# The first unit's x in two halves of tokens, LayerNorm steps and weight sums moved to VectorE, and a new order of all steps

### What is the reference?

```python
def _quantize(w):
    gamma = jnp.mean(jnp.abs(w))
    return jnp.clip(jnp.round(w / (gamma + EPS)), -1.0, 1.0)

def _L0_ffn_ref(x, w1, w2, w3):
    x1 = _bitlinear(x, w1)                 # x @ _quantize(w1).T
    x2 = _bitlinear(x, w2)
    hidden = jax.nn.sigmoid(x1) * x2
    return _bitlinear(hidden, w3)

x = x + 0.5 * _L0_ffn_ref(_layernorm(x), w1, w2, w3)
x = x + _L0_attn_ref(_layernorm(x), ...)   # projection, conv of 4 taps, silu, scan over tokens, gate, projection
x = x + 0.5 * _L0_ffn_ref(_layernorm(x), w1, w2, w3)
```

### What does the change do?

The load of unit 0's x is made in two DMAs of two tiles each, and statistics, aggregation, power, scaling, turning and splitting follow for each half by itself. The addition of epsilon and the shift of these halves are made on VectorE, the shift in one instruction instead of two; the power stays on GpSimd. A front bank now holds both k parts of one half of tokens instead of one k part of all tokens. The sums of |w1| are made on VectorE by a reduction with absolute value; those of |w2| and |w3| stay on ScalarE. The matmuls without use come in ten groups of three: 21 ahead of the first sum as before, and 9 new ones behind the sums of w2, ahead of the first gate. ScalarE's early Tanh, which had been its first step, comes behind the first steps of pass 1. All four lists of ORDER are new; among others, GpSimd's first mask block (bmask.0) goes from the start to the third unit, and two w1 quantizations go behind the split of x.

```diff
-KEEP = (12, 9, 4)
+KEEP = (3,) * 10
 "tensor":
-        keep.0 keep.1 wsum.0.0 wsum.0.1 T.0.0 T.0.1 wsum.1.0 wsum.1.1 gate.0 gate.1 gate.2 wsum.2.0 up.0.0
-        gate.3 gate.4 up.0.1 up.0.2 up.0.3 up.0.4 T.1.0 T.1.1 up.0.5 down.0.0 down.0.1 down.0.2 up.1.0 wnorm.0.0
+        keep.0 keep.1 keep.2 keep.3 keep.4 keep.5 keep.6 wsum.0.0 wsum.0.1 T.0.0 T.0.1 wsum.1.0 wsum.1.1 keep.7
+        keep.8 keep.9 gate.0 gate.1 gate.2 gate.3 up.0.0 gate.4 wsum.2.0 up.0.1 up.0.2 up.0.3 T.1.0 up.0.4 T.1.1
+        up.0.5 down.0.0 wnorm.0.0 down.0.1 down.0.2 T.2.0 T.2.1 up.1.0 up.1.1 up.1.2 down.0.3 down.0.4 down.0.5
...
 "vector":
-        stats.F.0 aggr.F.0 thr.0 mark.0.0 quant.0.0 mark.0.1 quant.0.1 quant.0.2 quant.0.3 quant.0.4 thr.1
-        xlo.0.0 xlo.0.1 mark.1.0 stats.F.1 quant.0.5 quant.1.0 mark.1.1 aggr.F.1 quant.1.1 quant.1.2 hid.0.0
-        thr.2 quant.1.3 quant.1.4 mark.2.0 quant.2.0 hid.0.1 hid.0.2 mark.2.1 quant.1.5 stats.F.2 hid.0.3
+        fstats.0 faggr.0 feps.0 fstats.1 faggr.1 feps.1 fshift.0 abs.0.0 abs.0.1 fshift.1 thr.0 mark.0.0
+        quant.0.0 mark.0.1 quant.0.1 quant.0.2 xlo.0.0 xlo.0.1 thr.1 quant.0.3 mark.1.0 quant.0.4 quant.0.5
+        quant.1.0 mark.1.1 stats.F.1 aggr.F.1 quant.1.1 hid.0.0 quant.1.2 quant.1.3 quant.1.4 hid.0.1 stats.F.2
+        aggr.F.2 thr.2 mark.2.0 hid.0.2 quant.1.5 quant.2.0 stats.F.3 winorm hid.0.3 hid.0.4 aggr.F.3 hid.0.5
...
 "scalar":
-        warm abs.0.0 abs.0.1 apply.F.0 abs.1.0 abs.1.1 xhi.0.0 xhi.0.1 abs.2.0 sig.0.0 sig.0.1 sig.0.2 hhi.0.0
+        fapply.0 fapply.1 abs.1.0 abs.1.1 xhi.0.0 xhi.0.1 sig.0.0 sig.0.1 abs.2.0 sig.0.2 sig.0.3 sig.0.4
...
 "gpsimd":
-        make.0 make.1 make.2 pow.F.0 make.3 make.4 make.5 bmask.0 pow.F.1 hlo.0.0 wimup hlo.0.1 hlo.0.2 xlo.1.0
+        make.0 make.1 make.2 make.3 fpow.0 fpow.1 make.4 make.5 pow.F.1 wimup hlo.0.0 pow.F.2 hlo.0.1 hlo.0.2
...
-        dts.1.0 dts.1.1 hlo.3.1 clear hlo.3.2 hlo.3.3 pow.M.2 hlo.3.4 hlo.3.5 edge.1.0 bmask.2 dts.1.14 pow.M.3
-        edge.1.1 dts.1.17 xnlo.2.0 xnlo.2.1 dts.2.0 dts.2.1 bmask.3 decay.1 edge.2.0 edge.2.1 dts.2.14 dts.2.17
+        dts.1.1 hlo.3.1 hlo.3.2 pow.M.2 hlo.3.3 hlo.3.4 hlo.3.5 edge.1.0 bmask.0 pow.M.3 dts.1.14 xnlo.2.0
+        xnlo.2.1 edge.1.1 dts.1.17 dts.2.0 dts.2.1 bmask.1 bmask.2 edge.2.0 clear edge.2.1 edge.3.0 bmask.3
...
+        def first_stats(dve, h):
+            stats = ln_buf["F"][0]
+            dve.wait_ge(first_x[h], 16)
+            for t in half_tiles(h):
+                ins = nc.vector.bn_stats(stats[:, t, :], X[:, 0, t, :])
+            ins.then_inc(first_ln[h], 1)
+
+        def first_eps(dve, h):
...
+            dve.wait_ge(first_ln[h], 2)
+            nc.vector.tensor_scalar(veps[:, cols], mv[:, cols, 1], LN_EPS, None, ALU.add).then_inc(first_ln[h], 1)
+
+        def first_power(pool, h):
...
+            pool.wait_ge(first_ln[h], 3)
+            nc.gpsimd.tensor_tensor(rstd[:, cols], veps[:, cols], mhalf[:, cols], ALU.pow).then_inc(first_pow[h], 1)
+
+        def first_shift(dve, h):
...
+            dve.wait_ge(first_pow[h], 1)
+            nc.vector.scalar_tensor_tensor(out=shift[:, cols], in0=mv[:, cols, 0], scalar=-1.0, in1=rstd[:, cols],
+                                           op0=ALU.mult, op1=ALU.mult).then_inc(first_shifted[h], 1)
+
+        def first_apply(act, h):
+            _, _, _, rstd, shift = ln_buf["F"]
+            act.wait_ge(first_shifted[h], 1)
+            for t in half_tiles(h):
+                ins = nc.scalar.activation(xnF[:, t, :], X[:, 0, t, :], ACT.Identity, scale=rstd[:, t:t + 1],
+                                           bias=shift[:, t:t + 1])
+            ins.then_inc(first_xn[h], 1)
+
+        def first_high(act, h):
+            front_wait(act, ("T", 0, h))
+            nc.scalar.activation(first_split(0, h), first_turned(h), ACT.Copy, scale=FS).then_inc(xhi_ready, 1)
+
+        def first_low(dve, h):
+            dve.wait_ge(xhi_ready, h + 1)
+            ins = nc.vector.scalar_tensor_tensor(out=first_split(1, h), in0=first_turned(h), scalar=FS,
+                                                 in1=first_split(0, h), op0=ALU.mult, op1=ALU.subtract)
+            front_kept(ins, ("T", 0, h))
...
         def pe_weight_sum(pe, i, k):
 
             parts = KH if i < 2 else 1
-            pe.wait_ge(absd, KH * i + k + 1)
+            if i == 0:
+                pe.wait_ge(w1_abs, k + 1)
+            else:
+                pe.wait_ge(absd, KH * (i - 1) + k + 1)
...
+            if key[0:2] == ("T", 0):
+                pe.wait_ge(first_xn[n], 1)
+                for t in half_tiles(n):
+                    at = (t - n * HT) * P
+                    for k in range(KH):
+                        ins = nc.tensor.transpose(first_turned(n)[:, k, at:at + P], xnF[:, t, k * P:(k + 1) * P], identf[:])
...
+                for h in range(HALVES):
+                    sp.dma_start(X[:, 0, h * HT:(h + 1) * HT], tokens(x_in, 0)[:, h * HT:(h + 1) * HT]).then_inc(first_x[h], 16)
...
-                nc.scalar.activation(ms[0][:], ones[:, 0:1], ACT.Tanh)
+                nc.scalar.activation(warmed[:], ones[:, 0:1], ACT.Tanh)
...
+            def abs_sum(dve, i, k):
+
+                dve.wait_ge(wl[i][k], 16)
+                nc.vector.tensor_reduce(wsum[:, k:k + 1], wst[i][:, k * FF:(k + 1) * FF], mybir.AxisListType.X, ALU.add,
+                                        apply_absolute_value=True).then_inc(w1_abs, 1)
```

More of the change, by code:

```diff
@@ L96 @@
[L96 to L100, removed]
@@ new lines @@
+        skipx.0 bg.0 z.3.0 yst.0 yoff.0 xt.1 z.3.1 xt.2 bg.1 tds.0 diag.0 yst.1 yoff.1 z.3.2 turn.0 bg.2 tds.1
+        skipx.1 diag.1 yoff.2 xt.3 yst.2 out.0 tds.2 turn.1 bg.3 skipx.2 diag.2 out.1 yst.3 yoff.3 z.3.3 turn.2
+        skipx.3 diag.3 T.4.0 out.2 turn.3 T.4.1 out.3 up.4.0 up.4.1 up.4.2 up.4.3 tt.0 down.4.0 tt.1 up.4.4
+        up.4.5 down.4.1 down.4.2 up.5.0 up.5.1 down.4.3 up.5.2 down.4.4 up.5.3 up.5.4 down.4.5 down.5.0 up.5.5
+        down.5.1 down.5.2 down.5.3 down.5.4 down.5.5
@@ L113 @@
[L113 to L117, removed]
@@ L123 @@
[L123 to L127, removed]
@@ new lines @@
+        conv.0.4.2 conv.0.4.3 hid.3.1 hid.3.2 res.2 stats.M.2 aggr.M.2 w.0 xwl.0.0 xwl.0.1 xwl.0.2 xwl.0.3
+        hid.3.3 hid.3.4 dts.1.8 conv.1.0.1 conv.1.0.2 dts.1.9 conv.1.0.3 conv.1.1.1 hid.3.5 conv.1.1.2 dts.1.10
+        conv.1.1.3 conv.1.2.1 conv.1.2.2 conv.1.2.3 res.3 stats.M.3 aggr.M.3 conv.1.3.1 dts.1.11 dts.1.12
+        dts.1.13 conv.1.3.2 conv.1.4.1 conv.1.3.3 dts.1.15 conv.1.4.2 conv.1.4.3 dts.1.16 xnlo.3.0 xnlo.3.1
+        state.0 w.1 xwl.1.2 xwl.1.0 xwl.1.1 xwl.1.3 dts.3.0 conv.2.0.1 dts.3.1 conv.2.0.2 conv.2.1.1 conv.2.2.1
@@ L130 @@
+        conv.3.5.2 conv.3.5.3 xdt.0 state.2 g.0 m.0 xdt.1 t2.0 xdt.2 g.1 s.0 t1.0 y.0 gate.0 t2.1 m.1 t1.1 g.2
+        s.1 ms.0 y.1 t2.2 xdt.3 gate.1 t1.2 m.2 s.2 g.3 ms.1 fin.0 m.3 y.2 fin.1 gate.2 stats.F.4 aggr.F.4 t1.3
+        t2.3 y.3 ms.2 gate.3 xlo.4.0 fin.2 stats.F.5 aggr.F.5 xlo.4.1 ms.3 fin.3 stats.F.6 aggr.F.6 hid.4.0
+        hid.4.1 hid.4.2 hid.4.3 xlo.5.0 xlo.5.1 hid.4.4 hid.4.5 hid.5.0 hid.5.1 hid.5.2 hid.5.3 hid.5.4 hid.5.5
+        res.4 res.5
     """),
     "scalar": parsed("""
-        warm abs.0.0 abs.0.1 apply.F.0 abs.1.0 abs.1.1 xhi.0.0 xhi.0.1 abs.2.0 sig.0.0 sig.0.1 sig.0.2 hhi.0.0
@@ L133 @@
[L133 to L147, removed]
@@ L148 @@
-        xhi.5.0 sig.4.3 hhi.4.2 xhi.5.1 hhi.4.3 sig.4.4 sig.4.5 hhi.4.4 hhi.4.5 sig.5.0 sig.5.1 hhi.5.0 sig.5.2
-        hhi.5.1 hhi.5.2 sig.5.3 sig.5.4 hhi.5.3 hhi.5.4 sig.5.5
+        fapply.0 fapply.1 abs.1.0 abs.1.1 xhi.0.0 xhi.0.1 sig.0.0 sig.0.1 abs.2.0 sig.0.2 sig.0.3 sig.0.4
+        hhi.0.0 apply.F.1 hhi.0.1 wisq hhi.0.2 xhi.1.0 xhi.1.1 apply.F.2 hhi.0.3 hhi.0.4 sig.0.5 xhi.2.0 sig.1.0
+        hhi.0.5 wihi sig.1.1 hhi.1.0 sig.1.2 warm xhi.2.1 hhi.1.1 hhi.1.2 apply.F.3 sig.1.3 sig.1.4 dmat hhi.1.3
@@ new lines @@
+        hhi.1.4 sig.1.5 apply.M.0 xhi.3.0 sig.2.0 hhi.1.5 t.0.0 t.0.1 xhi.3.1 hhi.2.0 expA sig.2.1 sig.2.2
+        dt.0.0 hhi.2.1 c.0.0 c.0.1 hhi.2.2 sig.2.3 sig.2.4 dts.0.2 w3last dts.0.3 hhi.2.3 dts.0.4 hhi.2.4 c.0.2
+        dts.0.5 dts.0.6 dts.0.7 c.0.3 silu.0.0 silu.0.1 sig.2.5 apply.M.1 sig.3.0 c.0.4 silu.0.2 hhi.2.5 hhi.3.0
+        silu.0.3 sig.3.1 t.1.0 sig.3.2 t.1.1 seg.0.0 sig.3.3 dt.1.0 hhi.3.1 hhi.3.2 dts.1.2 dts.1.3 sig.3.4
+        dts.1.4 dts.1.5 dts.1.6 dts.1.7 c.1.0 hhi.3.3 hhi.3.4 c.1.1 sig.3.5 apply.M.2 hhi.3.5 c.1.2 silu.0.4
@@ new lines @@
+        silu.1.0 silu.1.1 B.0.0 silu.1.2 c.1.3 c.1.4 t.2.0 t.2.1 apply.M.3 t.3.0 t.3.1 silu.1.3 dt.2.0 silu.1.4
+        seg.1.0 dts.2.2 dts.2.3 dt.3.0 dts.2.4 c.2.0 dts.2.5 c.2.1 c.2.2 dts.2.6 dts.3.2 c.2.3 dts.3.3 dts.3.4
+        dts.3.5 dts.3.6 dts.2.7 dts.3.7 B.1.0 c.2.4 silu.2.0 silu.2.1 c.3.0 c.3.1 silu.2.2 silu.2.3 silu.2.4
+        c.3.2 c.3.3 decays.0 decays.1 stack.0 decays.2 decays.3 c.3.4 decays.4 decays.5 decays.6 decays.7 ct.2.0
+        decays.8 decays.9 decays.10 decays.11 B.2.0 decays.12 decays.13 seg.2.0 decays.14 decays.15 decays.16
@@ L150 @@
```

(98 more changed lines are left out.)

54 lines of the change are left out of this document (28 added, 26 removed).

### What does the profiler show before the change?

How to read it: one execution, slowest core, us unless ns; L and a number is a source line. 1 busy time by engine, 2 the same in 40 slices (tenths; PEclk the granted TensorE clock), 3 DMA queues, 4 the chain that set the end, 5 groups by cost and what they waited for, 6 DMA issues and landing times.

```text
span 225.9 us, 6100 instructions; the slowest of 8 cores (221.7 to 225.9 us)
## 1 busy us (share of the span) xinstructions
PE 201.7 (89%) x1889; PEld 128.1 (57%) x1889; DVE 163.0 (72%) x335; ACT 174.8 (77%) x379; POOL 142.5 (63%) x204
## 2 busy tenths in 40 slices
PE   5449969999999999999799997889999798989994
PEld 3343446666654756556385443664675457568772
DVE  0387896594988888799959999994568486754441
ACT  2484776999998997898979999998788844754650
POOL 6485698887898847879848101224598867416550
PEclk9999988999999999999999999999999889999999
DMA  4999620000000000000000000000000000000002
GB/s 119 260 306 322 151 5 3 0 0 3 1 4 0 0 1 3 0 6 0 0 3 0 1 1 3 0 0 3 3 3 4 3 3 3 3 0 4 1 3 93
DMA packets 9487, 7.46 MB, mean 33 GB/s; under 512 B 4784, under 2 KB 8560, under 8 KB 9456
## 3 DMA queue, kind: packets, MB, share of 16 engines
q1 hardware_dynamic: 9456, 7.07, 11.6%
HBM read 6.55 MB, written 0.52 MB: 31 GB/s over the span
## 4 chain that ended last, share of the span: by engine, by line
PE 61%; ACT 12%; issue 10%; DVE 7%; POOL 6%; DMA 2%; ACTq 0%; DVEq 0%; POOLq 0%
PE bank L572 14%; PE bank L607 9%; PE bank L772 5%; PE bank L1213 4%; PE bank L1250 3%; PE bank L530 3%; PE bank L749 3%; DMA x<-x_in 2%; PE bank L763 2%; PE bank L1190 2%; PE bank L546 2%; PE bank L1180 2%; PE bank L1227 2%; DVE xc L1044 2%; PE bank L818 2%
## 5 line engine op out<-in xcount | busy, mean ns | idle before, releaser
L1044 DVE SCALAR_TENSOR_TENSOR xc_light<-bank,cw,xc_light 128x509 f32<-128x509 f32 x45 | 32.3, 741 | 2.3 <-ACT xc_light L860 1.2
L723 POOL TENSOR_TENSOR shared<-shared 128x512 f16<-128x512 f32 (+1 forms) x24 | 28.7, 1211 | 7.1 <-ACT shared L717 7.1
L772 PE MATMUL bank<-xnT,wi 128*128 128x512 f16 x126 | 29.7, 379 | 1.1 <-ACT lB L877 0.5
L572 PE MATMUL bank<-shared,w12T 128*128 128x512 f16 x132 | 30.6, 379 | 0.0
L607 PE MATMUL bank<-w3T,shared 128*128 128x256 f16 (+1 forms) x192 | 25.1, 283 | 0.0
L607 PEld LDWEIGHTS bank<-w3T,shared 128*128 128x128 f16 (+1 forms) x192 | 19.1, 101 | 5.8 <-issue 1.0
L1268 ACT ACTIVATE XB<-xdt 32x128 f32<-32x128 f32 x64 | 19.6, 307 | 1.9 <-PE bank L1213 1.2
L572 PEld LDWEIGHTS bank<-shared,w12T 128*128 128x128 f16 x132 | 12.8, 98 | 13.6 <-issue 0.2
L772 PEld LDWEIGHTS bank<-xnT,wi 128*128 128x128 f16 x126 | 11.6, 97 | 15.4 <-issue 4.0
L708 DVE SCALAR_TENSOR_TENSOR shared<-shared,bank 128x512 f32<-128x512 f32 (+1 forms) x19 | 12.6, 681 | 9.4 <-POOL shared L723 5.8
L717 ACT ACTIVATE shared<-shared 128x512 f16<-128x512 f32 (+1 forms) x24 | 14.3, 627 | 2.2 <-DVE shared L708 2.2
(11 more groups left out here) (204 smaller groups left out, 511.3 us busy)
## 6 DMA issues: line engine op xcount, KB each, us to landing
x<-x_in SPq DMA_DIRECT2D x4, 512.0 KB, 12.6
xc<-W_in_in SPq DMA_DIRECT2D x1, 1344.0 KB, 14.2
M<-w1T_in SPq DMA_DIRECT2D x2, 352.0 KB, 6.6
dec<-w2T_in SPq DMA_DIRECT2D x2, 352.0 KB, 8.3
xu<-w3T_in SPq DMA_DIRECT2D x1, 640.0 KB, 9.6
wo<-W_out_in SPq DMA_DIRECT2D x1, 512.0 KB, 5.2
out<-x SPq DMA_DIRECT2D x2, 256.0 KB, 2.2
zs<-mup_in SPq DMA_DIRECT2D x1, 256.0 KB, 11.8
```

Of the source, the lines that this page charges most:

```text
L572: ins = nc.tensor.matmul(dst[0:n, :], w12T[:, k, col:col + n], xsplit[f][j][:, k, 0:pass_tokens(f)], start=(k == 0 and j == 0), stop=(k == ...
L723: nc.gpsimd.tensor_tensor(low, src, high, ALU.subtract).then_inc(hlo_ready, 1)
L772: ins = nc.tensor.matmul(dst[:], wi16[jw][:, k, col:col + P], xnT[:, jx, k, :], start=(i == 0), stop=(i == len(PRODUCTS) - 1))
L1044: ins = nc.vector.scalar_tensor_tensor(out=dst[:, EDGE:], in0=src[:, EDGE - shift:UNIT - shift], scalar=cw[:, n, tap:tap + 1], in1=dst[:, ...
```

### What were the times without the change?

| | us |
|---|---|
| median of 3 runs (lowest, highest) | 227.33 (226.69, 227.38) |
| the profiled execution's own time | 227.5 |
| its span, slowest core (all cores) | 225.9 (221.7 to 225.9) |
| busy: TensorE, VectorE, ScalarE, GpSimd | 201.7, 163.0, 174.8, 142.5 |

### Did it help?

New time over old: 1.0106, so slower.

The changed kernel takes 229.88 us (median of 4 runs, 229.40 to 230.35) where the kernel before takes 227.36 us (4 runs, 226.69 to 227.93). The ratio is 1.0106, 95% interval 1.0076 to 1.0137: slower by 1.1%; the interval lies clear of 1, and the difference is under 2%.

The account below looks back on a forecast made before the run. No engine alone was taken to bound the front: loading and first LayerNorm meet w1's quantizing at the first gate. About 1.5 us saved by the first pass's end, carried on by TensorE: 227.33 - 1.5 = 225.8 us, range 223.8 to 228.2.

Parts of the forecast that it names:

- splitting x: Front, first LayerNorm: first half's statistics, power and apply run under the second half's load, so x stops being the late input.
- VectorE's quantizing: Front, ahead of the first gate: remains narrow; two w1 quantizations go behind the split, about 0.9 us of 1.77 for four.
- ScalarE's w2 sums: Front: the second w2 sum ran at 13.40 us without a wait; may start earlier, yet not before w2 lands.
- the table load: ScalarE, front: 1.28 us, coming behind the wait inside the first apply and falling in the first half's slack.
- the first gate: First gate matmul, at 17.25 us before the change: said to come 1.0 to 1.7 us sooner.
- the low half of x: VectorE, front: came at 15.71 us, lasting 1.29 us, before the change; estimated ready at 15.5 to 16.2 us.
- The first down matmul: Front feed-forward pass, set against the forecast of about 1.5 us less at the end of the first pass.
- four small GpSimd steps: Front, first LayerNorm: said to follow x's landing at 6.28 us, around a 1.06 us power.
- the new places: Masks, decay steps and second-pass statistics under the new order: might hold the chain between 100 and 150 us, costing 2.5 us.
- The step that failed: Behind the first pass: gapless TensorE carries the 1.5 us gain on; the new order may lose or win a few tenths.
- The strongest way to the other side: Between 100 and 150 us: new order holds the chain, costs 2.5 us, kernel takes 228.3 us; slower had chance 0.17.

### Why was the prediction wrong?

The prediction said 225.8 us and faster with a chance of 0.64; the time is 229.88 us, slower by 1.1%.

**The front came as forecast, in part by luck.** The prediction said that splitting x would take x off the late path, that VectorE's quantizing and ScalarE's w2 sums would then decide, that the table load would fall into slack, and that the first gate would come 1.0 to 1.7 us sooner. The mean core's first gate moved from 17.18 to 15.78 us, 1.40 us sooner; the low half of x ended at 15.93 us where 15.5 to 16.2 us was said. The first down matmul came 1.36 us sooner, against 1.5 us. But on the slowest core the gates did not wait for the low half: the sums of w2 and then 1.94 us of new matmuls without use ended last, at 16.34 us, and the prediction has no term for these matmuls. The profile shows the table load of 1.28 us beginning at 7.51 us behind the wait for the first shift, as said. The Trainium skill, in "ScalarE: Activation LUTs", section "Step-by-step: what each stage is for", says that the load is placed right before the activation that needs it; by that rule, the trace agrees.

One reading in the prediction was off, without weight in its sum: it counts four small GpSimd steps around the power of the first LayerNorm, and the trace has three (0.25, 0.24 and 0.20 us).

**The lead at the fourth residual was partly borrowed.** The fourth residual is that of the last unit's first feed-forward pass, at about 100 us; on the mean of the eight cores it comes 2.2 us sooner. The change put work off behind it: three VectorE steps that make unit 1's step sizes for the scan (its dt chain), and GpSimd's first mask blocks. Of the lead, 1.46 us was there at the third residual. The rest was gained between the third and the fourth, 18.14 us instead of 18.90 us; with the three steps back ahead of the fourth residual that took 19.77 us. And with the mask blocks and the clearing of a buffer back at their old places the fourth residual came 4.8 us later (106.61 against 101.82 us), with the first gate at 17.81 us instead of 15.78 us. So the front of the change is fast only with this work moved behind it. The prediction named the new places only as a way to lose, and did not count what they carried.

**The step that failed** is "TensorE is busy without a gap for tens of us behind it, which carries that on; the new order later may lose or win a few tenths". Its first half held: on core 0 of the changed kernel TensorE was busy for 64.65 of the 65 us from 35 to 100 us, and the lead of the first gate was still there at the third residual. The second half did not. Behind the fourth residual the mean core lost 4.4 us where a few tenths were allowed: 2.6 us between the fourth residual and the mask product M of the first tile (57.42 to 60.02 us) and 1.8 us in the tile phase, from the first to the fourth tile's M (26.53 to 28.33 us). The strongest way to the other side had the place right, 100 to 150 us, and 2.5 us for it; it lacked the tile phase, and slower had a chance of 0.17. Its 228.3 us lay just outside the range, 223.8 to 228.2 us.

**The main cause of the measured outcome lies behind the fourth residual: the new order of the steps there, with the work that was moved there.** On the mean core it costs 4.4 us, against a lead of 2.2 us at the residual and 0.4 us that comes back at the end. For 1.8 us of it, the tile phase, the order itself is shown to be the cause: in the three runs with the old lists of all four engines behind the residual (in two of them but for the places of a few GpSimd steps) it took 26.57, 26.92 and 26.82 us; in the changed kernel and in three runs that kept the new order there it took 28.30 to 28.39 us. That the tile phase began late in the first three does not explain it: with only the mask blocks and the clearing back, the first M came at 166.64 us, as late as in one of them, and the phase took 28.39 us. With the old lists of three engines from about 130 us on and GpSimd's new list it took 32.57 us, so the old lists help only where what they wait for comes in time. What inside the new order costs 1.8 us is not settled. The chain on core 0 has three gate projections among the first tiles instead of one, 1.3 to 1.4 us each, and that looks like the whole of it. Moving two of them ahead of the tile phase, together with the last conv projection, did not take it away: the phase took 29.41 us.

For the stretch of 2.6 us the cause is open between the order and the moved work. With the old order, the old places of the mask blocks and the three dt steps all back, the stretch took 57.94 us, as before to 0.5 us. With two blocks and the clearing alone back it stayed at 60.03 us; with the dt steps alone back at 60.46 us; with the last block moved from beside VectorE's copies at 60.19 us. So none of these displaced steps is the cause by itself; all of them back under the new order was not tried. And the old order with the displaced steps behind the residual took 63.85 and 65.20 us, with waits of 4.39 and 4.29 us at the seam. No run shows an order that holds the displaced steps there for less than the 60.02 us of the change.

The core that sets the time also keeps less of the front's lead than the mean core, 1.33 us at the latest fourth residual (105.69 to 104.36 us). On the two cores that ended last, three quantizations of w2 on VectorE took 4.38 and 3.96 us beside a GpSimd multiplication, where four other cores took 1.27 us. The prediction had no such term; that it costs the kernel time is read from one trace, and no run took it away alone.

**What stays open.** No run joined the front's lead to an old back: three tries took 235.4 to 236.6 us. In each of them ScalarE's old order also reached ahead of the fourth residual; in the two that kept the mask blocks out of the front this made it 2.0 us later (20.18 us from the third residual to the fourth instead of 18.14 us). That the change up to the tile phase with the old tile phase on all four engines would keep the 1.8 us was not tried.
